# Dispatch in three overlapping steps, and retrieval with eight load buffers and earlier state sums

### Which function is being tuned?

```python
logits = jnp.einsum('bnd,esd->bnes', xn, sn)
dispatch = jax.nn.softmax(logits, axis=1)
combine = jax.nn.softmax(logits.reshape(b, n, e * s), axis=-1)
slots = jnp.einsum('bnd,bnes->besd', xn, dispatch)
...
S_chunk = jnp.einsum('bnchk,bnchv->bnhkv', pkc, vc)
S_cum = jnp.cumsum(S_chunk, axis=1)
S_excl = S_cum - S_chunk
inter = jnp.einsum('bnchk,bnhkv->bnchv', pqc, S_excl)
A = jnp.einsum('bnchk,bndhk->bnhcd', pqc, pkc) * tri
intra = jnp.einsum('bnhcd,bndhv->bnchv', A, vc)
attn_out = ((inter + intra) / denom[..., None]).reshape(B, T, D) @ Wo.T
h_retrieved = jnp.einsum('btn,bthk,bnhkv->bthv', gates_cached, pq, S_cum)
s = gate_current * (x + attn_out) + h_retrieved
```

### What was edited?

Dispatch is unrolled over 11 steps without a loop. In step s, TensorE takes for each n of 0 to 7: the transpose of the row exponentials of tile n - 1 of batch s, the logits of its tile n, the transpose of a slot product and slot product n of batch s - 2. The column maxima of batch s - 1 are turned and spread at n = 0, now into a bank of the logits' ring, and its column exponentials run during step s. The logits buffer `lg` has three copies in place of two. Retrieval has eight buffers (NL) for each of its five loads in place of four, and a load is issued ahead of the store of the tile seven behind. TensorE takes the state sums (`add_states`) ahead of the wait for the second copy of the products, and the third fill ahead of the values. VectorE keeps the states after the first weighing, and divides ahead of the third. The core of the diff follows; lines removed from the loops that stand above, and renamed indices (`i % 4` to `i % NL`), are left out.

```diff
@@ -790,7 +790,7 @@
...
+        lg = [ph.sb(f"lg{u}", [P, TILES, E * P]) for u in range(3)]
         ec = ph.sb("ec", [P, 2, E, P])
...
@@ -838,12 +838,11 @@
...
+        logits_in = lambda s: s if s < B else None
+        widest_in = lambda s: s - 1 if 0 <= s - 1 < B else None
+        slots_of = lambda s: s - 2 if 0 <= s - 2 < B else None
+        STEPS_D = B + 2
+        ring = lambda s, x: pl[(s + x) % 2]
...
@@ -919,59 +930,80 @@
...
+            def logits(s, n):
+                into = ring(s, n + 1 if n else 0)
+                if n == 0:
+                    pe.wait_ge(*xt_in[s % 2](s // 2 + 1))
+                    pe.wait_ge(*l_copied(s * N - 1))
+                elif n == 1:
+                    pe.wait_ge(*l_copied(s * N + 1))
+                elif n == 2:
+                    pe.wait_ge(*mb_copied(s))
+                else:
+                    pe.wait_ge(*l_copied(s * N + n - 1))
+                for c2 in range(2):
+                    for c in range(2):
+                        mm = pe.matmul(into[:, 4 * c2:4 * c2 + 4], xt[s % 2][:, n, c],
+                                       sn_t[:, c, c2 * 512:c2 * 512 + 512], start=c == 0, stop=c == 1)
+                mm.then_inc(l_done.sem, 1)
...
+            def spread_max(s, b):
+                into = ring(s, 1)
                 pe.wait_ge(*diag_ready(b + 1))
-                pe.wait_ge(*nat_done(b * E))
+                pe.wait_ge(*l_copied(b * N + N))
                 for c in range(2):
-                    mm = pe.matmul(sl[:, c, :], ones[:, :], diag[:, 4 * c:4 * c + 4], start=True, stop=True)
+                    mm = pe.matmul(into[:, 4 * c:4 * c + 4], ones[:, :], diag[:, 4 * c:4 * c + 4], start=True, stop=True)
                 mm.then_inc(mb_done.sem, 1)
...
+
+            def slots(b, m):
+                if m == 0:
+                    pe.wait_ge(*xs_in[b % 2](b // 2 + 1))
+                    pe.wait_ge(*ed_done(b * N + N))
+                pe.wait_ge(*nat_done(b * E + m - 1))
+                for n in range(N):
+                    mm = pe.matmul(sl[:, m % 2, 0:D + 1], lg[b % 3][:, n, m * P:m * P + P], xs[b % 2][:, n],
+                                   start=n == 0, stop=n == N - 1)
+                mm.then_inc(slot_done.sem, 1)
+
+            def turn_slots(s, b, m):
+                pe.wait_ge(*nat_done(b * E + m + 1))
+                pe.wait_ge(*slt_copied(b * E + m - 1))
+                if m == E - 1:
+                    pe.wait_ge(*maxd_done(min(s, B)))
+                pe.wait_ge(*ect_copied(min(s * N + (m + 1) % E, B * N)))
+                for c in range(2):
+                    mm = pe.transpose(tp[:, 4 * (m % 2) + c], nat[:, m % 2, c * P:c * P + P], ident[:, :])
+                mm.then_inc(slt_turned.sem, 1)
+
+            for s in range(STEPS_D + 1):
+                b, c, d = logits_in(s), widest_in(s), slots_of(s)
+                for n in range(N):
+                    turned = (c, N - 1) if n == 0 else (b, n - 1)
+                    if turned[0] is not None:
+                        if s >= 3:
+                            pe.wait_ge(*slt_copied((s - 3) * E + (n or N) - 1 + (N if n else 0)))
+                        turn_ec(*turned)
+                    if b is not None:
+                        logits(b, n)
+                    if n == 0:
+                        if c is not None:
+                            turn_run(c)
+                        if d is not None:
+                            slots(d, 0)
+                        if s >= 3:
+                            turn_slots(s, s - 3, E - 1)
+                        if c is not None:
+                            spread_max(s, c)
+                    elif d is not None:
+                        turn_slots(s, d, n - 1)
+                        slots(d, n)
 
         @block.scalar
         def _(ac):
@@ -981,34 +1013,52 @@
...
+            for s in range(STEPS_D + 1):
+                b, c, d = logits_in(s), widest_in(s), slots_of(s)
                 for n in range(N):
...
+                    if b is not None:
+                        logit_tile(b, n)
+                    if n and d is not None:
+                        copy_slot(d, n - 1)
+                    if b is not None:
+                        exp_row(b, n)
+                    if n == 0:
+                        if s >= 3:
+                            copy_slot(s - 3, E - 1)
+                        if c is not None:
+                            copy_max(s, c)
+                    elif c is not None:
+                        exp_column(c, n - 1)
+                if c is not None:
+                    exp_column(c, N - 1)
 
...
@@ -1038,43 +1088,52 @@
...
+            for s in range(STEPS_D):
+                b, c, d = logits_in(s), widest_in(s), slots_of(s)
+                for n in range(N):
+                    turned = (c, N - 1) if n == 0 else (b, n - 1)
+                    if turned[0] is not None:
+                        copy_ect(*turned)
+                    if n == 0 and c is not None:
+                        widest(c)
+                    if b is not None:
+                        row_max(b, n)
+                        column_max(b, n)
+                    if d is not None:
+                        share(d, n)
+
+
 def experts(nc, slots_t, w1, b1_t, w2, b2, eo):
 
...
@@ -1720,6 +1779,7 @@
 
 
 RB = 4
+NL = 8
...
@@ -1790,8 +1850,8 @@
...
-        sig = lambda name, unit=1: ph.event(name, unit, credit=5)
-        loaded = [sig(f"loaded{u}", 16 * 5) for u in range(4)]
+        sig = lambda name, unit=1: ph.event(name, unit, credit=NL)
+        loaded = [sig(f"loaded{u}", 16 * 5) for u in range(NL)]
...
@@ -1833,25 +1893,29 @@
...
+            def load(t, k, i):
+                u = i % NL
+                sp.wait_ge(*s_done(t + 1 - NL))
+                for dst, src in ((qkT[:, u], qk_t[t].rearrange("p (c t) -> p c t", t=P)),
+                                 (pk[:, u], pk_d[t]),
+                                 (vp[:, u], v_d[t].rearrange("p (h d) -> p h d", d=VP)),
+                                 (gt[:, u], gates_d[t]), (xn[:, u], xn_d[t])):
+                    sp.dma_start(dst, src).then_inc(loaded[u].sem, 16)
...
-                        sp.dma_start(dst, src).then_inc(loaded[u].sem, 16)
-
-            rounds_of(sp, body, 4)
+                    load(*at)
+                if at := behind(k, i, NL - 1):
+                    store(*at)
+
+            rounds_of(sp, body, NL - 1)
...
@@ -1986,12 +2050,14 @@
                     products(*new)
                 for f in range(min(fills - 1, 2)):
                     read_states(*old, f)
+                if newer:
+                    add_states(*newer)
                 if new:
                     pe.wait_ge(*a_copied(2 * new[0] + 2))
                 if done:
                     turn_on(*done)
-                if newer:
-                    add_states(*newer)
+                if fills == 4:
+                    read_states(*old, 2)
                 if old:
                     if done:
                         pe.wait_ge(*on_copied(done[0] + 1))
@@ -2000,8 +2066,6 @@
                     if newer:
                         pe.wait_ge(*s_kept(8 * newer[0] + 8))
                     project(*done)
-                if fills == 4:
-                    read_states(*old, 2)
                 if old:
...
@@ -2085,22 +2149,25 @@
...
             def body(k, i):
                 newer, _, old, done = (behind(k, i, lag) for lag in range(4))
                 fills = FILLS[old[2]] if old else 0
-                for f in range(min(fills - 1, 2)):
-                    weigh(*old, f)
+                if fills > 1:
+                    weigh(*old, 0)
                 if newer:
                     keep_states(*newer)
+                if fills > 2:
+                    weigh(*old, 1)
                 if done:
                     finish(*done)
-                if fills == 4:
+                if old:
+                    divide(*old)
+                if fills > 3:
                     weigh(*old, 2)
                 if old:
-                    divide(*old)
                     weigh(*old, fills - 1)
 
             rounds_of(ve, body, 3)
```

More of the change, by code:

```diff
@@ L854, in _, with load_t, load_s @@
             ph.give_credits(sp)
[L856 to L860, removed]
+            def load_t(b):
+                if b >= 2:
+                    sp.wait_ge(*l_done(b * N - N))
+                sp.dma_start(xt[b % 2][:, :, :, :], xn_t[b * N:b * N + N].rearrange("i p c t -> p i c t")) \
+                    .then_inc(xt_in[b % 2].sem, 16)
+            def load_s(b):
+                if b >= 2:
+                    sp.wait_ge(*slot_done(b * E - E))
+                sp.dma_start(xs[b % 2][:, :, 0:D], xr[b * N:b * N + N].rearrange("i p d -> p i d")) \
+                    .then_inc(xs_in[b % 2].sem, 16)
             def store_ec(b, n):
@@ L864, in store_ec, with store_slot @@
                 sp.dma_start(ec_t[b * N + n], ect[:, n % 2]).then_inc(ect_stored[n % 2].sem, 16)
```

(131 more changed lines are left out.)

44 lines of the change are left out of this document (13 added, 31 removed).

### Where does the old version spend its time?

One profiled execution on the slowest core, in us unless ns is written; L12 is line 12 of the kernel. 1 busy time (PEld: TensorE's weight loads), 2 busy tenths in 40 slices (PEclk: granted clock), 3 DMA queues, 4 the chain that ended last, 5 costly groups with the idle time before them and its releaser, 6 DMA issues. The chain is left out here.

```text
span 4629.0 us, 86177 instructions
## 1 busy us (share of the span) xinstructions
PE 3973.9 (86%) x26448; PEld 2795.4 (60%) x26448; DVE 2821.8 (61%) x5176; ACT 1891.8 (41%) x3625; POOL 1389.0 (30%) x1724
## 2 busy tenths in 40 slices
PE   8959999999788888789989989996677767699998
PEld 5534444444255565579978868874555555477776
DVE  7967878778344434245434446664545555588887
ACT  4527777777533323246411124442222222233333
POOL 5522222222113113100000012213333333477776
PEclk9969999999899998889999989997888888899999
DMA  6874445444222222132257734442222222111111
GB/s 220 283 155 86 85 85 93 83 86 81 70 84 80 91 73 90 46 108 102 82 183 237 229 109 144 144 138 84 77 73 74 78 77 68 55 54 54 52 52 52
DMA packets 399180, 476.59 MB, mean 103 GB/s; under 512 B 91793, under 2 KB 302353, under 8 KB 397906
## 3 DMA queue, kind: packets, MB, share of 16 engines
q1 hardware_dynamic: 396754, 464.82, 35.5%
q0 software_dynamic: 2176, 8.39, 0.6%
HBM read 269.60 MB, written 201.88 MB: 102 GB/s over the span
## 5 line engine op out<-in xcount | busy, mean ns | idle before, releaser
L706 ACT ACTIVATE at_pt<-at_st 128x512 f32<-128x512 f32 x1152 | 625.3, 596 | 216.4 <-PE at_st L621 202.2
L743 DVE TENSOR_REDUCE at_parts<-at_sm 128x8 f32<-128x1024 f32 x320 | 390.3, 1220 | 151.4 <-PE at_sm L604 98.2
L573 POOL TENSOR_SCALAR_AFFINE_SELECT at_pt<-at_pt 128x256 f32<-128x256 f32 x512 | 199.5, 408 | 716.8 <-ACT at_pt L706 716.8
L621 PEld LDWEIGHTS at_st<-at_qs,at_ks 64*128 64x128 f32 x1536 | 134.7, 191 | 378.9 <-ACT at_pt L706 336.3
L621 PE MATMUL at_st<-at_qs,at_ks 64*128 64x512 f32 (+3 forms) x1536 | 294.2, 421 | 76.9 <-ACT at_pt L706 52.8
L741 DVE TENSOR_REDUCE at_parts<-at_sm 128x2 f32<-128x1024 f32 x256 | 312.4, 1220 | 32.1 <-PE at_sm L597 28.6
L897 POOL TENSOR_TENSOR di_lg<-di_lg,di_mb 128x1024 f32<-128x1024 f32 x64 | 166.0, 2631 | 544.9 <-ACT di_mb L1000 544.9
L638 PE MATMUL at_o<-at_pt,at_vs 128*32 128x512 f32 (+3 forms) x3072 | 327.1, 514 | 0.7 <-ACT at_nmt L695 0.4
L2071 DVE SCALAR_TENSOR_TENSOR rt_acc<-rt_p_r,rt_gt,rt_acc 128x256 f32<-128x256 f32 x512 | 247.2, 483 | 111.5 <-PE rt_p_r L1942 93.8
L597 PE MATMUL at_sm<-at_ks,at_qs 48*128 48x128 f32 (+3 forms) x2304 | 274.8, 327 | 42.6 <-DMA at_ks<-s_qk_parts 28.0
L2017 ACT ACTIVATE rt_asb<-rt_p_g 128x1024 f32<-128x1024 f32 x128 | 124.0, 1021 | 370.1 <-PE rt_p_g L1921 370.1
(11 more groups left out here) (232 smaller groups left out, 8502.9 us busy)
## 6 DMA issues: line engine op xcount, KB each, us to landing
s_qk_parts<-pr_part_t SPq DMA_DIRECT2D x64, 512.0 KB, 5.0
s_ec_t<-di_ect SPq DMA_DIRECT2D x64, 512.0 KB, 2.6
mx_ect<-s_ec_t SPq DMA_DIRECT2D x64, 512.0 KB, 3.6
at_qs<-s_qk_parts SPq DMA_DIRECT2D x192, 128.0 KB, 4.2
at_ks<-s_qk_parts SPq DMA_DIRECT2D x192, 128.0 KB, 6.6
s_o_t<-at_ot SPq DMA_DIRECT2D x64, 256.0 KB, 2.3
mx_ot<-s_o_t SPq DMA_DIRECT2D x64, 256.0 KB, 3.8
s_v<-pm_vp SPq DMA_DIRECT2D x64, 256.0 KB, 2.3
```

Of the source, the lines that this page charges most:

```text
L621: mm = pe.matmul(st[(2 * n + par) % 3][:, at:at + w], ks[u][half(par, 64), r, j * P:j * P + P], qs[u][half(par, 64), r, q0:q0 + w], start= ...
L706: ac.activation(pt[n % NP][:, par], st[(2 * n + par) % 3][:, :], ACT.Exp, scale=DH ** -0.5) \
L743: ve.tensor_reduce(to[:, :, at:at + 3 * step_of + 1:step_of], sm[m % 2][:, :, :].rearrange("p a (x n) -> p a x n", n=P), AX.X, ALU.max).th ...
```

### How fast was the old version?

| | us |
|---|---|
| median of 3 runs | 4630.83 |
| profiled execution, its time | 4630.6 |
| its span in the profile | 4629.0 |
| TensorE matmul busy in the span | 3973.9 (86%) |
| VectorE busy | 2821.8 (61%) |
| ScalarE busy | 1891.8 (41%) |
| GpSimd busy | 1389.0 (30%) |

### What did the forecast say?

The prediction took TensorE, busy without waits, to bound dispatch's merged steps, and TensorE's two waits to lie on retrieval's path. Gains of 120 and 125 us, together 245, from 4631 gave 4386 us; predicted 4385, between 4310 and 4465.

### Did it help?

Change in run time: -5.5%.

The kernel after takes 4375.55 us, the median of 4 runs (4367.40 to 4378.12), against 4626.41 us for the kernel before in the same rounds (4 runs). The ratio is 0.9452, 95% interval 0.9426 to 0.9477: 251 us less. The profiled execution spans 4376.5 us, 252.5 less than the 4629.0 of before.

What follows compares the result with a forecast made beforehand.

Steps and rivals of the forecast that it cites:

- 120 us from dispatch: Dispatch, 744.0 us before: six merged steps, two of logits alone, two of slots alone and some 20 us set-up make about 625 us.
- 125 from retrieval: Retrieval, 811 us before: two TensorE waits removed, 143 us in all, of which 125 us were counted as gain.
- A merged step of dispatch: Dispatch: slot products of an earlier batch between logit tiles hide copy, maximum and exponential; 74.8 us in place of 87.6.
- The two steps of logits alone: Dispatch: two steps with logits and no slot products, forecast at some 45 us each.
- The two steps of slots alone: Dispatch: two steps with slot products and no logits, forecast at some 32 us each.
- Both waits of retrieval on the path: Retrieval: TensorE's waits for loads (44.4 us in 32 tiles) and kept states (26.9) removed, 2.2 us a tile, 143 us.
- the second gain: Retrieval: earlier sums let VectorE keep states during ScalarE's copies, removing 26.9 us of waiting before the output projection in 32 tiles.
- 18 us given back: Retrieval: on tiles with many states VectorE's updates, up to 15 a tile, become the bound; 143 us counted as 125.
- The case for a slower kernel: Merged dispatch steps over 105 us and retrieval already bound by VectorE give about 4690 us; chance of slower 0.03.

### Why the total came out as predicted, and its two terms did not

The larger part of the measured 251 us is retrieval, which fell by 180.5 us (806.9 to 626.4): 104 us of TensorE's waits, and 76 us of its busy time, since the same matmuls ran at a higher granted clock. The main cause is that loads now come early and that the new instruction orders use them; the gain needs both. With the eight load buffers and their earlier loads alone retrieval fell by 51 us, to 755.6; with the new orders alone, on four buffers, it grew by 33 us, to 839.4. With eight buffers, VectorE's new order alone takes it from 755.6 to 664.4 us, and TensorE's new order takes it on to 626.4. Dispatch brought the other 74 us (739.0 to 664.7).

The prediction said 4385 us, a gain of 245, as 120 us from dispatch and 125 from retrieval. The total was right by luck, because two errors met: dispatch brought 46 us less than its term, retrieval 55 more.

- **A merged step of dispatch (logits of one batch among the slot products of another) bound by TensorE alone: right, and better than forecast.** The prediction put it at 74.8 us, the busy time of a step before. It took 67.9, because those 74.8 us held matmuls at the lower granted clock: over such a step the clock was 0.92 before and 1.00 after, and the logits matmul went from a mean of 625 to 592 ns. In six steps this is 41 us more gain. The Trainium skill, "Perfetto Trace Analysis", section Optimization Strategy, says that where the most contended engine changes over time, interleaving these stretches may improve performance; the gain is there in the steps that hold both kinds of work (67.9 against 87.6 us), though here TensorE was the busiest engine with either kind (39.5 of 45.8 us in the first batch's logits, against 27.5 of VectorE).
- **The two steps of logits alone (the first two, before slot products begin) at some 45 us each: failed.** They took 78.0 and 78.3 us. The prediction names no row for the 45 us; they fit the kernel before, where the first batch's logits and their transposes take 45.8 us (1248.7 to 1294.5 us) and the logits of a tile go ahead of the transpose of the tile before it. The change turned this round, and where no slot product lies between, the chain of copy, maximum and exponential stands open: TensorE waits 3.64 us a tile and has a clock of 0.83 and 0.85. With the logits put first in those two steps alone they took 45.3 and 51.5 us, and the whole kernel 4323.74 us in place of 4375.55. This step cost 66 us.
- **The two steps of slots alone (the last two) at some 32 us each: too low.** They took 78.9 us together, 15 more than forecast. TensorE was busy for 66.3 of them; the wait that the term left out is that of each transposed slot product for VectorE's division, 10.7 us in all, which the logits cover in a merged step.
- **Both waits of retrieval on the path, 143 us: the direction was right, the reason only half.** The wait for loads fell from 95.5 to 15.8 us, and what is left is the first tile's; that for the kept states fell from 50.4 to 21.3. But the waits do not add up as separate terms: with the loads early and nothing else, the wait for the kept states grew from 50.4 to 106.0 us; in the tile read from the trace, VectorE weighed two fills (4.12 us) before it kept the states. With the orders new and the loads late, the wait for loads grew to 190.1 us instead. The prediction gave the second gain to the early sums; undoing VectorE's order alone cost 118 us of the whole kernel, undoing TensorE's alone 46.
- **18 us given back where VectorE's weighing becomes the bound, 125 us left: mis-sized.** The part that comes back is there: the matmuls that read the states wait 18.5 us for VectorE, against 0.6 before. Other waits of TensorE that the sum does not have moved too: the transpose of the normalised values waits 4.0 us for ScalarE's second copy of the products in place of 47.5, while the state sums wait 20.6 us for its first copy (4.1 before) and the values 22.3 us for the copied transpose (0.9 before). All told TensorE's idle time fell by 104 us. What the sum had no term for at all is the busy time: the same matmuls took 496 us in place of 572, at a granted clock of 0.95 in place of 0.85. Over the kernels tried, this busy time falls as the clock rises: 590.8 us at 0.81, 553.1 at 0.88, 515.8 at 0.92. How much of these 76 us a faster clock alone would have brought was tried with matmuls of no use in the wait for loads of the kernel before: the clock rose to 0.94 and retrieval shortened by 14 us; since the added matmuls may have cost up to 50 us themselves, the clock's own share stays open, by estimate between 14 and 64 us. The Trainium skill, "TensorE: Matmul & The Clock Gate", section Loop structure matters more than you think, says that a loop which waits for a transfer between its matmuls lets TensorE go cold; the traces agree in part: the clock is 0.81 with 190.1 us of waiting for loads and 0.85 with 95.5, but with that wait down to 15.4 us and the wait for VectorE grown it is 0.88, and 0.95 with both short.
- **The case for a slower kernel** was merged steps of over 105 us from waits between four engines in fixed order. It did not come: the six merged steps have 407.4 us of TensorE busy time in 407.4 us.

### What carries over to other kernels?

A wait that ends last hides the one behind it: before taking its whole length as gain, look where the next wait on the same chain would end, and in which order the engine that ends it works; here early loads were worth 51 us alone and 180 with the orders that use them. When a loop is overlapped in more steps, size the first and last steps by their own instruction order, not by that of the loop before. And where a change removes waits of TensorE, give the sum a term for the same matmuls at a higher clock, taken from the busy times at either clock.

### What did the runs show of the hardware?

The busy time of unchanged matmuls moved by 13% with TensorE's granted clock: 572.3 us at 0.85 and 496.2 us at 0.95 in retrieval, for the same 5728 records; with nothing changed but three overwritten matmuls a tile in the wait for loads, the other matmuls took 496.6 us at 0.94. That work of no use, 108.4 us in all, did not make the kernel before slower: the median was 10 us lower, at the edge of what the executions can tell (ratio 0.9979, 0.9959 to 0.9999).
